# Doubling levels of a delta-rule recurrence on pairs of tiles, with the root of beta in keys and values

### Which function is being tuned?

```python
q = silu(dw_causal_conv(hidden @ Wq, conv_q_w))   # k and v in the same way
beta = sigmoid(hidden @ Wb)
q, k = l2norm(q), l2norm(k)
v, kb = v * beta[..., None], k * beta[..., None]
T = where(tri_strict, -einsum('bhnid,bhnjd->bhnij', kbc, kc), 0)   # by chunks
for i in range(1, c):
    T = T.at[..., i, :i].add(einsum('bhnj,bhnji->bhni', T[..., i, :], T[..., :, :i]))
T = T + eye(c)
u, w = T @ vc, T @ kbc
def step(S, (qi, ki, ui, wi)):
    attn = where(mask_incl, qi @ ki.T, 0)
    u_i = ui - wi @ S
    o_i = qi @ S + attn @ u_i
    return S + ki.T @ u_i, o_i
outs = [dw_causal_conv(v, local_w), dw_causal_conv(v, mid_w), delta_out, v]   # 7 and 25 taps
```

### What was edited?

The scale by beta is split evenly: keys and values are each multiplied by the root of beta, the keys together with their norm factor. So the product of keys has beta's roots on both sides, and T no longer needs a scale by beta in each eviction; the tensors `nbeta`, `nbc` and `kb` go, and so does the small matmul that gathered beta's rows. `roots` computes the root. A negated copy of the turned keys is kept (by VectorE for the prefix, by ScalarE for the own tiles), so that the key product comes out negative. In the own half the normalising multiplications move from VectorE to GpSimd.

All jobs of a level are done on two tiles at once, with 512 columns an instruction on ScalarE and VectorE; matmuls keep their sizes and number. The turned block and the product of a level go to two different banks of PSUM, so `products` waits for the grown T and the masked keys alone, and `corrections` waits for both branches. T of the own tiles has a tensor of its own. `turn_back`, the key products and the query products of the own tiles come in prefix levels 2, 3 and 4 (before: 0, 1 and 2), the full turning of the prefix's T in own level 0, and the states' steps one level later. Taps are shared out anew among the levels: VectorE's convolution has 1, 3 and 3 taps in prefix levels 1, 2 and 5 and 4 in each own level, the other 5 of 36 behind the last level; ScalarE makes its 28 tap products as 2 in each prefix level from 3 on and 4 in each own level.

```diff
-                nbeta = sb("nbeta", [P, NT, H], F32, sQ)
+                root = sb("root", [P, NT, H], F32, sQ)
...
+                T_own = sb("T_own", [P, NB, 2 * D], F32, sQ)
                 vb = sb("vb", [P, NT, D], F32, sQ)
                 kn = sb("kn", [P, NT, 2, P], F32, sQ)
...
+                ts_r, ku_m, ku_r, bn_c, bn_own, upl, ucl = (lsem(n) for n in (
+                    "T_seconds", "KU_masked", "KU_seconds", "minus_k_back", "own_minus_k_back", "T_all_turned", "U_all_copied"))
+                Tsec = qT
...
+                        def products_of(own, with_q, made):
+                            pe.wait_ge(bk_c, of_pair(own, NJ - 1))
+                            pe.wait_ge(bn_own if own else bn_c, NJ)
+                            pe.wait_ge(vt_c, of_pair(own, NJ - 1))
+                            for j in range(NJ):
+                                if with_q:
+                                    pe.wait_ge(t0, of_pair(1, j))
+                                for i in range(2):
+                                    b = 2 * j + i
+                                    t = NB * own + b
+                                    for h in range(H):
+                                        r = head_rows(h)
+                                        at = (2 * i + h // 2) * P
+                                        m = pe.matmul(PS[:, NB * own + 2 * j + h % 2, at:at + P], kn[r, t, h // 2, :],
+                                                      qn[r, b, h // 2, :] if with_q else minus_kn(t)[r, h // 2, :], start=True, stop=True)
+                                m.then_inc(made, 1)
+                        def turn_T(own, n, j):
+                            pe.wait_ge(ts_r, of_level(own, n, j))
+                            for q in range(4):
+                                m = pe.transpose(PS[:, NB * own + 2 * j, q * P:(q + 1) * P], Tsec[:, j, q * P:(q + 1) * P], ident[:, :])
+                            m.then_inc(up, 1)
+                        def turn_all(own):
+                            for b in range(NB):
+                                pe.wait_ge(xc, of_level(own, NL - 1, b // 2))
                                 for h in range(H):
+                                    m = pe.transpose(PS[:, NB * own + b, h * P:(h + 1) * P], T_duo(own, b // 2)[:, b % 2 * H + h, :], ident[:, :])
+                                m.then_inc(upl, 1)
+                        def products(own, n, j):
+                            pe.wait_ge(ku_r, of_level(own, n, j))
+                            if n:
+                                pe.wait_ge(xc, of_level(own, n - 1, j))
                             else:
+                                pe.wait_ge(t0, of_pair(own, j))
                             s = LEVELS[n + 1]
+                            for q in range(4):
+                                m = pe.matmul(PS[:, NB * own + 2 * j + 1, q * P:(q + 1) * P].rearrange("p (h n s) -> p h n s", h=2, s=s), KUsec[:, j, q * P:(q + 1) * P],
+                                              firsts_of(T_duo(own, j)[:, 2 * q:2 * q + 2, :], s), start=True, stop=True)
                             m.then_inc(pp, 1)
...
+                        def corrections(own, n, j):
+                            pe.wait_ge(uc, of_level(own, n, j))
+                            pe.wait_ge(pc, of_level(own, n, j))
+                            for q in range(4):
+                                t = NB * own + 2 * j + q // 2
+                                m = pe.matmul(PS[:, NB * own + 2 * j, q * P:(q + 1) * P], U[:, t, q % 2, :], u[t][:, q % 2 * P:(q % 2 + 1) * P], start=True, stop=True)
                             m.then_inc(xp_, 1)
...
-                            pe.wait_ge(kb_r, 2 * NB * (own + 1))
+                            pe.wait_ge(ucl, (own + 1) * NB)
...
-                                    m = pe.matmul(PS[head_rows(h), t % NB // 2, c:c + P], kb[:, t, h * DH:(h + 1) * DH], U[:, t, h, :], start=True, stop=True)
+                                    m = pe.matmul(PS[head_rows(h), t % NB // 2, c:c + P], kt[:, t, h * DH:(h + 1) * DH], U[:, t, h, :], start=True, stop=True)
...
                         for n in range(NL):
-                            for t in passes(0):
-                                turn_T(t, n)
+                            for j in range(NJ):
+                                products(0, n, j)
+                                turn_T(0, n, j)
+                            if n == 2:
+                                turn_back(1)
+                            if n == 3:
+                                products_of(1, False, gp)
+                            if n == 4:
+                                products_of(1, True, kqm)
+                            for j in range(NJ):
+                                corrections(0, n, j)
+                        pe.wait_ge(am, NJ)
+                        for n in range(NL):
+                            for j in range(NJ):
+                                products(1, n, j)
+                                turn_T(1, n, j)
+                            if n == 0:
+                                turn_all(0)
                             if n == 1:
-                                products_of(1, False, gp, gc)
-                            if n == 2:
-                                pe.wait_ge(gc, NT)
-                                products_of(1, True, kqm, am)
-                            for t in passes(0):
-                                products(t, n)
-                            if n == 0:
-                                turn_back(1)
-                            for t in passes(0):
-                                corrections(t, n)
-                        for t in passes(0):
-                            turn_T(t, NL)
-                        pe.wait_ge(am, NB)
-                        for n in range(NL):
-                            for t in passes(1):
-                                turn_T(t, n)
-                            for t in passes(1):
-                                products(t, n)
-                            if n == 0:
                                 values(0)
-                            if 2 <= n <= NB:
-                                less_wS(n - 1)
-                            for t in passes(1):
-                                corrections(t, n)
-                            if 1 <= n <= NB:
-                                state(n - 1)
-                        for t in passes(1):
-                            turn_T(t, NL)
+                            if n > 2:
+                                less_wS(n - 2)
+                            for j in range(NJ):
+                                corrections(1, n, j)
+                            if n > 1:
+                                state(n - 2)
...
+                        def take_back(own):
+                            for j in range(NJ):
+                                act.wait_ge(bk_p, of_pair(own, j))
                                 if own:
...
+                        def seconds(dst, src, s):
+                            return act.activation(dst.rearrange("p (h n s) -> p h n s", h=2 * H, s=s), seconds_of(src, s), ACT.Copy)
+                        def take_T(own, n, j):
+                            if n:
+                                act.wait_ge(xc, of_level(own, n - 1, j))
+                            else:
+                                act.wait_ge(t0, of_pair(own, j))
+                            do(seconds(Tsec[:, j, :], T_duo(own, j), LEVELS[n + 1]), ts_r, lag=1)
+                        def take_KU(own, n, j):
+                            if n or own:
+                                act.wait_ge(pp, of_level(own, n - 1, j))
+                            act.wait_ge(ku_m, of_pair(own, j))
+                            do(seconds(KUsec[:, j, :], all_heads(KU, own, j), LEVELS[n + 1]), ku_r, lag=1)
+                        def take_U(own, n, j):
+                            act.wait_ge(up, of_level(own, n, j))
+                            do(act.activation(U[:, duo(own, j), 0:2, :].rearrange("p t a n -> p t (a n)"), by_tile(NB * own + 2 * j), ACT.Copy), uc, lag=1)
+                        def take_all(own):
                             for t in passes(own):
...
+                                do(act.activation(U[:, t, :, :].rearrange("p h n -> p (h n)"), PS[:, t, :], ACT.Copy), ucl, lag=1)
...
-                        take_qk(0)
+                        take_qk(0, 0)
+                        take_qk(0, 1)
                         take_v(0)
-                        take_qk(1)
+                        take_qk(1, 0)
                         take_back(0)
+                        take_qk(1, 1)
                         take_v(1)
-                        take_KU(0, 0)
+                        for j in range(NJ):
+                            take_KU(0, 0, j)
+                            take_T(0, 0, j)
                         for n in range(NL):
-                            take_T(0, n)
-                            take_U(0, n)
```

(171 more changed lines are left out.)

233 lines of the change are left out of this document (87 added, 146 removed).

### What does the profiler show before the change?

One profiled execution on the slowest core, in us unless ns is written; L12 is line 12 of the kernel. 1 busy time (PEld: TensorE's weight loads), 2 busy tenths in 40 slices (PEclk: granted clock), 3 DMA queues, 4 the chain that ended last, 5 costly groups with the idle time before them and its releaser, 6 DMA issues.

```text
span 542.4 us, 7671 instructions; the slowest of 8 cores (539.3 to 542.4 us)
## 1 busy us (share of the span) xinstructions
PE 425.7 (78%) x2417; PEld 334.4 (62%) x2417; DVE 345.3 (64%) x963; ACT 251.0 (46%) x723; POOL 78.4 (14%) x84
## 2 busy tenths in 40 slices
PE   3894557876878885999688978898999988796760
PEld 3454446765768885359546763666888877685520
DVE  0367667999289678545648589873942253568557
ACT  1367525565677863142255757522222256892200
POOL 3003312123343556000010000000000000000000
PEclk9987767999888899788787999999999999999575
DMA  8700000000000040465520003050000000000001
GB/s 212 214 10 16 0 0 1 3 1 0 2 0 1 2 156 0 101 157 94 143 76 0 2 0 128 28 156 0 1 1 1 0 1 2 0 1 1 0 1 39
DMA packets 23385, 21.06 MB, mean 39 GB/s; under 512 B 10683, under 2 KB 21832, under 8 KB 22832
## 3 DMA queue, kind: packets, MB, share of 16 engines
q1 hardware_dynamic: 23216, 20.56, 13.8%
q0 software_dynamic: 128, 0.02, 0.2%
HBM read 20.00 MB, written 0.56 MB: 38 GB/s over the span
## 4 chain that ended last, share of the span: by engine, by line
PE 29%; DVE 12%; ACT 6%; issue 3%; ACTq 0%; DVEq 0%
PE PS L1913 5%; PE PS L1920 5%; PE PS L1441 3%; ACT sc L1451 2%; PE PS L2001 2%; PE PS L1877 2%; PE PS L1423 2%; PE PS L2378 1%; DVE sc L1487 1%; PE PS L1993 1%; PE PS L294 1%; PE PS L1554 1%; PE PS L1432 1%; PE PS L1716 1%; PE PS L1891 1%
## 5 line engine op out<-in xcount | busy, mean ns | idle before, releaser
L906 POOL TENSOR_TENSOR ywo<-ywo 128x512 f32<-128x512 f32 x26 | 34.7, 1358 | 71.4 <-ACT ywo L777 71.4
L620 PE MATMUL PS<-ident,U 128*128 128x128 f32 x96 | 18.7, 327 | 20.8 <-ACT U L803 20.3
L1913 PE MATMUL PS<-bias,bk 128*128 128x256 f32 x128 | 32.8, 381 | 1.5 <-ACT bias L300 1.5
L1920 PE MATMUL PS<-bv,xvw 128*128 128x256 f32 x128 | 32.5, 379 | 0.0
L1954 ACT ACTIVATE xvw<-PS 128x256 f32<-128x256 f32 x32 | 12.3, 384 | 40.8 <-PE PS L1913 40.7
L620 PEld LDWEIGHTS PS<-ident,U 128*128 128x128 f32 x96 | 11.5, 156 | 27.2 <-ACT U L803 20.3
L1451 ACT ACTIVATE sc<-PS,minus_max,rq 128x78 f32<-128x78 f32 x64 | 25.7, 433 | 5.4 <-DVE minus_max L1480 5.3
L2270 POOL TENSOR_TENSOR resid<-xa,bet 128x512 f32<-128x512 f32 x2 | 2.5, 1266 | 173.3 <-DVE xa L255 173.3
L1913 PEld LDWEIGHTS PS<-bias,bk 128*128 128x128 f32 x128 | 24.0, 190 | 5.1 <-ACT bias L300 2.0
L1920 PEld LDWEIGHTS PS<-bv,xvw 128*128 128x128 f32 x128 | 24.3, 190 | 3.4
L470 DVE SCALAR_TENSOR_TENSOR acckv<-rawkv,convw,acckv 128x512 f32<-128x512 f32 x24 | 16.3, 746 | 15.5 <-ACT acckv L438 15.5
(11 more groups left out here) (448 smaller groups left out, 1106.6 us busy)
## 6 DMA issues: line engine op xcount, KB each, us to landing
bk<-in_L_xattn_Wkv SPq DMA_DIRECT2D x1, 2048.0 KB
bv<-in_L_attn_k SPq DMA_DIRECT2D x1, 2048.0 KB, 13.4
bk<-in_L_attn_kT SPq DMA_DIRECT2D x1, 2048.0 KB, 8.0
bv<-in_L_attn_v SPq DMA_DIRECT2D x1, 2048.0 KB, 10.2
bias<-biasrow SPq DMA_DIRECT2D x16, 77.0 KB, 4.5
ywq<-in_L_ffn_w1T SPq DMA_DIRECT2D x1, 1024.0 KB, 5.2
ywo<-in_L_ffn_w2T SPq DMA_DIRECT2D x1, 1024.0 KB, 8.6
ywq<-in_L_xattn_Wq SPq DMA_DIRECT2D x1, 1024.0 KB, 5.3
```

The lines of the kernel that those rows point to most:

```text
L620: m = pe.transpose(PS[:, t, pr * P:(pr + 1) * P], Tsec[t][:, pr * P:(pr + 1) * P], ident[:, :])
L906: do(pool.tensor_tensor(early[:, c, :], early[:, c, :], prod[:, c, :], ALU.add), taps_p, lag=1)
L1913: m = pe.matmul(PS[:, 4 + k % 2, 0:W], bk[:, c, n * P:(n + 1) * P], xsT[:, c, half * W:(half + 1) * W], start=c == 0, stop=c == ND - 1)
L1920: m = pe.matmul(PS[:, 6 * half + i, 0:D], gl[:, k % 3, i * P:(i + 1) * P], bv[:, n, :], start=n == 0, stop=n == BC - 1)
```

### How fast was the old version?

| | |
|---|---|
| median of 3 runs | 546.48 us (544.5 to 548.84) |
| the profiled execution's own time | 544.13 us |
| its span on the slowest core | 542.4 us (cores: 539.3 to 542.4) |
| PE, DVE, ACT, POOL busy | 425.7, 345.3, 251.0, 78.4 us |
| matmuls, DVE, ACT and POOL instructions | 2417, 963, 723, 84 |

### Did it help?

Change in run time: -5.2%.

The changed kernel took 518.36 us (median of 5 runs), the kernel before 547.14 us beside it; the ratio is 0.948, with a 95% interval of 0.944 to 0.952. The prediction was 515 us, with a range of 503 to 529. In some executions the cores of one die run at a lower granted clock and the whole takes some per cent longer; ratios compare executions without this, and rows are of cores without it.

What follows compares the result with a forecast made beforehand. In-order VectorE and ScalarE were taken to fill most of the doubling levels' loop. Savings of 22 (prefix), 10 (own) and 2, less 3 for leftover taps, made 31 us: 546.5 - 31 = 515 us, range 503 to 529.

Steps and rivals of the forecast that it cites:

- The removed wait: In the recurrence's doubling levels, products no longer wait for turned blocks; listed as removed, with no separate size.
- half of the instructions: In the doubling levels, 96 evictions become 24, 48 predicated copies 24, and ScalarE's 144 level copies 72.
- Fewer, wider instructions: In the doubling levels, 512-column jobs save VectorE 16 and 3 us; ScalarE's copies go from 59 to 43 us.
- The closed hole: Prefix levels: the 14 us from 71.0 to 85.3 us closes; the levels take about 40 us instead of 62, saving 22.
- The own levels: Doubling levels of the four own tiles: 58 us become 48, ScalarE being the limit with 43 us of work; saving 10.
- The ends: Outside the levels: shorter start of T against added roots and negated keys saves 2 us; leftover taps cost 3.
- The five taps left over: After the levels: five taps of 0.93 us each, partly exposed, cost 3 us.
- The strongest way to slower: Levels: less overlap and ScalarE's products waiting for GpSimd's sums keep a level at 10.5 us; 552 us, chance of slower 0.02.

Runs made afterwards that it cites:

- both orders put back: Changed kernel with TensorE turning both pairs before products and ScalarE copying turned blocks before next key columns: ratio to before 1.003 with products waiting, 1.006 without.

### Why was the prediction right in its sum, and what carried it instead of what I named?

The prediction said 515 us and the kernel took 518.4, a gain of 28.8 us where 31 had been forecast (26 us against the 544 us that the kernel before took at other times).

**The main cause** is where the products stand in TensorE's queue. With turnings put back ahead of products, and nothing else changed, the kernel took 0.996 (0.994 to 0.998) of the time before, against 0.948 for the whole change: 0.048 of the 0.052 gained. Products that stand behind turnings wait for ScalarE's copies of T though they use none of them. TensorE's idle time ahead of turnings was 20.8 us in the kernel before, 0.1 us in the changed one and 22.5 us with the order put back. In the changed kernel it waits 12.4 us ahead of products instead, mostly for the grown T that they need; over turnings, products and corrections together it waits 21.1, 15.3 and 29.7 us. VectorE's idle time ahead of the products' evictions was 20.3, 5.7 and 34.0 us. The Trainium skill, page "TensorE: Matmul & The Clock Gate", section "Step-by-step: what each phase is for", says that matmuls stay in program order and that TensorE only pulls weight loads ahead. By that rule an independent matmul gains nothing until it is issued ahead of the waiting one, and the traces agree: in one own level with turnings ahead the products' matmuls started 1.09 us behind the start of the turnings and 2.56 us behind that of the growths, and in the changed kernel 0.84 us behind that of the growths.

This shows that the gain needs the order, not that the order alone would bring it. Between the first eviction of a product and the last growth the levels took 119.8 us before, 91.7 in the changed kernel and 110.1 with the order put back: 18.4 of the 28.1 us are the order's, and the other 9.7 are left without it. They hardly reach the whole time, as the sum of the branches then stands 4.7 us behind the last growth instead of 0.4, behind taps left over, and the stages behind it took some 2 us more. Products ahead of turnings on four single tiles, with the rest of the kernel before, were not tried.

**The removed wait** was named as one of the things removed, beside "half of the instructions", but the sum was worked out from busy times and hid its weight. The wait as such is worth nothing by itself: with both orders put back, the kernel with the wait took 1.003 of the time before and without it 1.006. Its removal matters because only products that do not need the turned block can be issued ahead of it. What makes such products possible was read from the code, not measured: in the kernel before a tile's product is written over its turned block, in the same columns of one PSUM bank, so it has to wait until ScalarE has copied that block; in the changed kernel the two have banks of their own. The Trainium skill, page "PSUM — Partial Sum Buffer", section "PSUM bank collisions raise a hardware error", warns that two engines must not use one bank in the same partitions at once; no run here shows it.

**Fewer, wider instructions** were to save VectorE 16 us in evictions and 3 in growths, and ScalarE 16 in copies. This was the step that failed in size. A growth of 512 columns had a median of 0.72 us and an eviction 0.69, as estimated, but counting 96 x 0.344 us overstated the narrow ones, since neighbours overlap: they kept VectorE busy for 27.1 us before, 16.5 after, so 10.6 saved and not 16; growths went from 20.0 to 18.5 us, 1.5 and not 3. ScalarE's 144 copies of the levels kept it busy for 50.7 us and not 59, the 72 wide ones for 44.1, so 6.6 saved and not 16. The changed kernel with all level instructions at the narrow widths again had 10 us more busy time on the two engines and took 0.957 (0.951 to 0.963) of the time before: widths are worth 3 to 5 us of the gain, with intervals that just overlap.

**The closed hole** (own keys and queries normalised ahead of the first growth, 14.3 us) was to give most of the prefix's 22 us. The first growth came 3.6 us after the first eviction, but the prefix levels as a whole saved 17.8 us, not 22: 44.1 us instead of the 40 forecast. Most of what is missing goes with TensorE's clock, which the forecast did not name: on the four cores whose granted clock was 0.92 in these levels, the slowest one among them, they took 44.1 us, and on the four where it stayed at 1.00 41.4 or 41.5. The move alone, made in the kernel before, changed nothing (0.999, 0.997 to 1.002): the hole shrank by 8.7 us and the levels behind it grew by 7.5. There VectorE was nearly full before (busy in 44.8 of 48.1 us), and the granted clock was lower with the move (0.82 instead of 0.94); which of the two took the gain is open. Undone in the changed kernel it cost 7 to 8 us (0.964, 0.960 to 0.968). So it is a part of the gain that exists only in the changed loop; the shares of the parts do not add up to the whole.

**The own levels** were to save 10 us, being ScalarE's, and saved 10.3 (57.9 to 47.6 us). The number was right by luck, as its reason was not: with TensorE's order put back and ScalarE's work unchanged these levels took 60.5 us, so it is not ScalarE's work that sets their length. Nor was ScalarE the fullest engine in the changed kernel: it was busy in 37.0 us and not 43, and VectorE in 42.9 of the 47.6. TensorE's granted clock in the own levels was 0.88 before, 1.00 in the changed kernel and 0.92 with the order put back, and it was busy for 46.6, 38.4 and 45.5 us with nearly the same number of matmuls.

**The ends**: 2 us were forecast ahead of the levels and 2.7 came. The five taps left over cost 3 us as forecast: the first turning of a branch comes 5.9 us behind the last growth instead of 2.6. Behind it the later stages took 1.7 us more on the cores compared, a term that the forecast put at nothing and that no run explains. The terms as measured, 17.8 + 10.3 + 2.7 - 3.3 - 1.7 = 25.8 us, are the difference of the two spans (542.4 and 516.6); the 28.8 us of the medians hold 3 us more, by which the profiled execution of the kernel before was below its median.

**The strongest way to slower**, two pairs overlapping less than four tiles so that a level still takes 10.5 us, comes near to what happens when turnings stand ahead: a level then takes 9.2 us instead of 10.0 before and 7.6 in the changed kernel, and pairs, wide instructions, root of beta and the new schedule together give 2 us in 544.

Where the order's cost arises is partly shown. With it put back the 12 levels got 18.4 us longer, 5.5 in the prefix levels and 12.9 in the own ones; one own level showed 1.6 us more between growth and first eviction. The first eviction, behind the first turnings too, came 2.4 us later in the median of eight cores (69.4 and 67.0 us). The rest of the 24 to 26 us is not located. The own levels pay more in part because late evictions push VectorE's taps into the chain: with both orders put back and products made to wait, taps moved behind the growths shortened the own levels from 62.0 to 52.9 us. TensorE's lower clock is there in the same levels; what it costs by itself was not separated.

### What carries over to other kernels?

Removing a dependency in a loop over in-order engines gave nothing here until the freed job was also issued ahead of the one that waits; look at the idle time in front of the waiting group in the queue that both share. To undo one part of a change fairly, run its orders without its waits too: here that showed that the orders alone cost the whole gain and the wait nothing. A change of schedule that closed a hole gave nothing in the old loop and 7 to 8 us in the new one, so test it in both, and read the granted clock beside the times. Before adding up the durations of many short instructions, compare their sum with the busy time of the group.

### What did the runs show of the hardware that I had not expected?

Narrow instructions back to back on VectorE overlap in the records: 96 evictions of 128 columns with a mean of 0.281 us were busy 21.1 us in all, 0.22 each, so count times mean overstates what merging them saves.

After TensorE had stood for 3.06 us in the kernel with both orders put back and no added wait, its next stretch (135.3 to 140.6 us) showed a granted clock of 0.68, a mean of the two levels 1.2 and 2.4 GHz, and 16 product matmuls took 3.19 us; one level later, at a granted clock of 1.00 and after shorter waits, 16 took 1.95 us. Columns: stretch, its length, busy us (instructions) of PE, PEld, DVE, ACT, POOL, granted clock, DMA.

```profile
135.30:140.60 5.30, 4.73 (x26) 4.37 (x28) 1.62 (x3) 3.60 (x7) 2.54 (x2) 0.68 0.01 3
...
148.70:152.00 3.30, 3.02 (x24) 2.67 (x24) 0.87 (x3) 3.04 (x6) 1.15 (x1) 1.00 0.00 0
```

In that level the late product was thus paid twice: in the wait, and in a slower TensorE after it.

Like waits did not lower the clock on every core. In the changed kernel TensorE was busy in 1.18 us of the 4 from 92 to 96 us on core 7 and in 1.13 us on core 2. In the next 4 us core 7 (first row) had a granted clock of 0.50, the lower level, and made 17 matmuls; core 2 (second row) kept 1.00 and made 42. The columns are as above.

```profile
96.00:100.00 4.00, 3.72 (x17) 3.75 (x18) 1.43 (x3) 2.59 (x5) 0.00 (x0) 0.50 0.00 0
...
96.00:100.00 4.00, 3.83 (x42) 3.70 (x44) 1.32 (x3) 3.86 (x7) 0.73 (x1) 1.00 0.00 0
```
